# A cross-attention kernel: a new order of work in the last two batches, and sums of probabilities a step later

## The diff under test

- Steps 1 to 13: `probability_sums(b - 1)` moves from the end of a step to behind `scores(b, 0)` of the next, with a semaphore of its own (`sums_done`); ScalarE keeps the first scores before it copies the attention out; VectorE's `keep_k(n, 2)` and `keep_k(n, 3)` move ahead of additions of chunks; in step 0 a copy moves ahead of `key_variances`.
- Tail: the eight score groups of batches 14 and 15 follow each other with a key or output projection between; `scores(14, 0)` moves into step 13. Values of batch 14, its sums and the whole value projection of batch 15 follow.
- Batch 14's sums come from its probabilities by products with ones (`near_sums`), stay in PSUM, and are inverted there (`near_invert`, `near_scale`), without the way through `recip_dram`.
- The last quad's output is one product of 400 columns a piece, three head groups first (`most_out`), then the fourth (`rest_out`); each piece is stored whole.

```diff
 # TensorE
+            def near_sums():
+                pe.wait_ge(out_ready, PIECES - 1)
+                for g in range(G):
+                    for c in range(SC):
+                        for j in range(HG):
+                            at = slice(HEAD_DIM * j, HEAD_DIM * (j + 1))
+                            last = nc.tensor.matmul(near_bank[at, g * T:(g + 1) * T], ones[0:rows[c], 0:HEAD_DIM],
+                                                    far_probs[0:rows[c], g, c, j * T:(j + 1) * T],
+                                                    start=c == 0, stop=c == SC - 1)
+                last.then_inc(near_av, 1)
...
+            def most_out(m):
+                if m == 0:
+                    pe.wait_ge(attn_lo, 2 * QN)
+                    pe.wait_ge(s_kept, SC * G * B)
+                for g in range(G - 1):
+                    if m == 0:
+                        pe.wait_ge(last_lo, g + 1)
+                    split_product(piece_banks[m][:, 0:QCOLS], woh[:, g, out_columns(m)], wol[:, g, out_columns(m)],
+                                  attnTh[:, g], attnTl[:, g], g == 0, False)
+
+            def rest_out(m):
+                g = G - 1
+                if m == 0:
+                    pe.wait_ge(last_lo, G)
+                split_product(piece_banks[m][:, 0:QCOLS], woh[:, g, out_columns(m)], wol[:, g, out_columns(m)],
+                              attnTh[:, g], attnTl[:, g], False, True).then_inc(final_in_psum, 1)
...
             for b in range(LAST - 1):
                 n = b + 1
                 scores(b, 0)
+                if b >= 1:
+                    probability_sums(b - 1)
...
+                if b == LAST - 2:
+                    scores(LAST - 1, 0)
                 for g in range(G):
                     values(b, g)
-                probability_sums(b)
...
             b = LAST - 1
-            for g in range(G):
-                scores(b, g)
-                k_projection(LAST, g)
-            v_projection(LAST, 0)
-            scores(LAST, 0)
-            v_projection(LAST, 1)
-            scores(LAST, 1)
-            for g in range(G):
-                values(b, g)
-            probability_sums(b)
-            scores(LAST, 2)
-            v_projection(LAST, 2)
-            scores(LAST, 3)
-            out_projection(PIECES - 2)
-            out_projection(PIECES - 1)
-            last_values(0)
-            last_values(1)
-            last_values(2)
-            early_out(0)
-            last_values(3)
-            for m in range(1, DC):
-                early_out(m)
-            for m in range(DC):
-                last_out(m)
+            scores(b, 1)
+            probability_sums(b - 1)
+            k_projection(LAST, 0)
+            scores(b, 2)
+            k_projection(LAST, 1)
+            scores(b, 3)
+            k_projection(LAST, 2)
+            scores(LAST, 0)
+            k_projection(LAST, 3)
+            scores(LAST, 1)
+            out_projection(PIECES - 2)
+            scores(LAST, 2)
+            out_projection(PIECES - 1)
+            scores(LAST, 3)
+            for g in range(G):
+                values(b, g)
+            near_sums()
+            v_projection(LAST, 0)
+            v_projection(LAST, 1)
+            v_projection(LAST, 2)
+            for g in range(G):
+                last_values(g)
+            for m in range(DC):
+                most_out(m)
+            for m in range(DC):
+                rest_out(m)
 # ScalarE
             for b in range(LAST - 1):
                 n = b + 1
+                keep_scores(b, 0)
                 if b >= 1:
                     keep_attn(b - 1)
-                keep_scores(b, 0)
...
 # VectorE
+            def near_invert():
+                dve.wait_ge(near_av, 1)
+                nc.vector.reciprocal(recip_bc[:], near_bank[:, 0:GT]).then_inc(near_inverted, 1)
+
+            def near_scale():
+                dve.wait_ge(near_inverted, 1)
+                first = (QB - 2) * T
+                nc.vector.tensor_tensor(attnT[:, :, first:first + T],
+                                        ps_av[:, 0:GT].rearrange("p (g t) -> p g t", g=G),
+                                        recip_bc[:].rearrange("p (g t) -> p g t", g=G),
+                                        ALU.mult).then_inc(attn_scaled, 1)
...
                 if b % QB == 0 and b >= QB:
-                    keep_k(n, 2)
                     split_attn_lo(b // QB - 1, 0)
                     split_attn_lo(b // QB - 1, 1)
                 column_maximum(b, 3)
+                keep_k(n, 2)
                 add_chunks(b, 1)
-                if b % QB != 0 or b < QB:
-                    keep_k(n, 2)
                 shift(b, 3)
+                keep_k(n, 3)
                 add_chunks(b, 2)
-                keep_k(n, 3)
-                add_chunks(b, 3)
                 keep_nT_lo(b + 2, 1)
+                if b < LAST - 2:
+                    add_chunks(b, 3)
```

More of the change, by code:

```diff
@@ L155, in piece_bank @@
             return ps_w[:, 1] if u == PIECES - 1 else out_bank
-        last_probs = q_sb[:, :, 0:SC * GT].rearrange("p g (c n) -> p g c n", c=SC)
+        far_probs = q_sb[:, :, 0:SC * GT].rearrange("p g (c n) -> p g c n", c=SC)
         def probs_of(b):
-            return probs if b < LAST else last_probs
+            return far_probs if b == LAST - 1 else probs
         def k_bank(b, g):
@@ L169, in v_bank @@
                 return ps_w[:, c]
-            return ps_w[:, 1 if b == LAST and c == 1 else 2]
-        last_banks = [ps_av[:], ps_w[:, 2], ps_w[:, 0], ps_w[:, 1]]
+            if b == LAST:
+                return (ps_w[:, 2], ps_w[:, 1], ps_s[:, 0])[c]
+            return ps_w[:, 2]
+        last_banks = [ps_av[:], ps_w[:, 2], ps_w[:, 1], ps_w[:, 0]]
+        near_bank = ps_w[:, 0]
         piece_banks = [ps_s[:, m] for m in range(DC)]
@@ L208, in xattn_program @@
         partly_added, added = sem("partly_added"), sem("added")
-        shifted, probs_ready, av_done = sem("shifted"), sem("probs_ready"), sem("av_done")
+        shifted, probs_ready = sem("shifted"), sem("probs_ready")
+        av_done, sums_done = sem("av_done"), sem("sums_done")
         attn_kept, recips_ready = sem("attn_kept"), sem("recips_ready")
@@ L213, in xattn_program @@
         out_in_psum, out_ready, stored = sem("out_in_psum"), sem("out_ready"), sem("stored")
-        early_in_psum, early_ready = sem("early_in_psum"), sem("early_ready")
+        near_av, near_inverted = sem("near_av"), sem("near_inverted")
         last_av, last_inverted, last_scaled = sem("last_av"), sem("last_inverted"), sem("last_scaled")
@@ L328, in _ @@
             for b in range(B):
-                if b >= 1:
+                if 1 <= b < LAST:
                     write_recips(b - 1)
@@ L359, in _ @@
             for m in range(DC):
-                sp.wait_ge(early_ready, m + 1)
-                sp.dma_start(outT[m * P:(m + 1) * P, (QN - 1) * QCOLS:(QN - 1) * QCOLS + EARLY],
-                             x_last[:, m, 0:EARLY]).then_inc(stored, 16)
-            for m in range(DC):
                 sp.wait_ge(final_ready, m + 1)
-                sp.dma_start(outT[m * P:(m + 1) * P, QN * QCOLS - T:QN * QCOLS],
-                             x_last[:, m, EARLY:QCOLS]).then_inc(stored, 16)
-            sp.wait_ge(stored, 16 * (PIECES + 2 * DC))
+                sp.dma_start(outT[m * P:(m + 1) * P, (QN - 1) * QCOLS:QN * QCOLS], x_last[:, m]).then_inc(stored, 16)
+            sp.wait_ge(stored, 16 * (PIECES + DC))
         @block.tensor
@@ L483, in v_projection @@
                     pe.wait_ge(v_kept, SC * b)
-                elif b == LAST and c == 1:
-                    pe.wait_ge(k_kept, G * B)
                 elif b == LAST:
-                    pe.wait_ge(v_kept, SC * b + 1)
+                    if c == 1:
+                        pe.wait_ge(out_ready, PIECES)
+                    elif c == 2:
+                        pe.wait_ge(s_kept, SC * G * B)
                 else:
@@ L528, in values @@
                         h = HG * g + j
[L529 to L532, removed]
+                        last = nc.tensor.matmul(ps_av[at, g * T:(g + 1) * T],
+                                                v_sb[0:rows[c], b % 2, c, h * HEAD_DIM:(h + 1) * HEAD_DIM],
+                                                probs_of(b)[0:rows[c], g, c, j * T:(j + 1) * T],
+                                                start=c == 0, stop=c == SC - 1)
+                if g == G - 1:
+                    last.then_inc(av_done, 1)
             def probability_sums(b):
@@ L542, in probability_sums @@
                                                 start=g == 0, stop=g == G - 1)
-                last.then_inc(av_done, 1)
+                last.then_inc(sums_done, 1)
+            def near_sums():
[6 more added lines that the diff above has]
+                                                    far_probs[0:rows[c], g, c, j * T:(j + 1) * T],
+                                                    start=c == 0, stop=c == SC - 1)
```

(117 more changed lines are left out.)

## The computation

```python
# x: 16 x 100 x 512, ctx: 16 x 361 x 512, all float32; 16 heads of 32
a = layer_norm(ctx) * ln_gamma + ln_beta
Q, K, V = x @ Wq.T, a @ Wk.T, a @ Wv.T             # split into heads
scores = einsum('bhtd,bhsd->bhts', Q, K) * 32 ** -0.5
attn = softmax(where(mask, scores, -inf))           # the mask is all ones
out = einsum('bhts,bhsd->bhtd', attn, V) @ Wo.T
return x + tanh(gate) * out
```

## Where the time went without the edit

| what | value |
|---|---|
| time, median of 3 runs (lowest, highest) | 492.19 us (489.53, 492.83) |
| profiled execution: own time; span of its trace | 491.48 us; 489.7 us |
| busy in the span: TensorE, VectorE, ScalarE, GpSimd | 471.2 (96%), 395.8 (81%), 333.1 (68%), 99.1 us (20%) |
| granted TensorE clock, 440 to 460, 460 to 475, 475 to 490 us | 1.00, 0.85, 0.84 |
| TensorE busy in these stretches | 18.05 of 20, 12.27 of 15, 12.41 of 15 us |
| VectorE busy in these stretches | 17.31, 13.12, 5.57 us |

### Profiler output for the unedited kernel

How to read it: one execution, slowest core, us unless ns; L and a number is a source line. 1 busy time by engine, 2 the same in 40 slices (tenths; PEclk the granted TensorE clock), 3 DMA queues, 4 the chain that set the end, 5 groups by cost and what they waited for, 6 DMA issues and landing times.

```text
span 489.7 us, 13075 instructions
## 1 busy us (share of the span) xinstructions
PE 471.2 (96%) x5502; PEld 406.1 (83%) x5502; DVE 395.8 (81%) x665; ACT 333.1 (68%) x567; POOL 99.1 (20%) x71
## 2 busy tenths in 40 slices
PE   9999999899999898999999999999999999999978
PEld 8989887787878687888788887878888888897768
DVE  6486899587889879798969788978899697969882
ACT  4562667688786887877777887687873857556730
POOL 1000013122222131222222121213122222222410
PEclk9999999899999999999999999999999999999979
DMA  8985340322222240505041423222121404010011
GB/s 278 318 258 154 122 136 33 105 55 72 89 92 70 60 135 1 190 4 177 17 133 60 120 75 111 67 70 80 52 65 21 129 2 141 28 56 3 23 49 55
DMA packets 32755, 45.36 MB, mean 93 GB/s; under 512 B 6520, under 2 KB 24872, under 8 KB 32696
## 3 DMA queue, kind: packets, MB, share of 16 engines
q1 hardware_dynamic: 32696, 44.53, 29.8%
HBM read 40.45 MB, written 4.07 MB: 91 GB/s over the span
## 4 chain that ended last, share of the span: by engine, by line
PE 40%; DVE 34%; POOL 9%; issue 9%; ACT 5%; DMA 1%; SPq 1%; POOLq 0%; DVEq 0%; ACTq 0%
POOL maxima L930 9%; DVE probs L1121 9%; PE ps_w L372 8%; PE ps_w L373 7%; PE ps_w L374 7%; DVE maxima L1112 5%; DVE maxima L1116 5%; PE ps_s L509 4%; PE ps_av L529 3%; DVE kT L1106 2%; DVE prob_sums L1132 2%; ACT probs L752 2%; ACT ctx_sb L781 2%; PE ps_s L372 2%; PE ps_s L373 2%
## 5 line engine op out<-in xcount | busy, mean ns | idle before, releaser
L930 POOL PARTITION_ALL_REDUCE maxima<-maxima x64 | 97.1, 1517 | 349.1 <-DVE maxima L1116 348.9
L752 ACT ACTIVATE probs<-ps_s,key_all 128x400 f32<-128x400 f32 x180 | 110.2, 683 | 24.8 <-PE ps_s L509 22.8
L759 ACT ACTIVATE probs<-probs 128x1200 f32<-128x1200 f32 x60 | 72.5, 1208 | 63.2 <-DVE probs L1121 63.2
L1121 DVE TENSOR_TENSOR probs<-probs,maxima 128x1200 f32<-128x1200 f32 x60 | 84.3, 1406 | 29.6 <-POOL maxima L930 29.4
L509 PEld LDWEIGHTS ps_s<-q_sb,kT 32*128 32x128 f32 x1536 | 49.2, 188 | 17.7 <-issue 16.4
L509 PE MATMUL ps_s<-q_sb,kT 32*128 32x100 f32 x1536 | 60.0, 285 | 0.0
L1132 DVE TENSOR_TENSOR prob_sums<-prob_sums,probs 128x400 f32<-128x400 f32 x60 | 50.5, 841 | 2.1
L372 PE MATMUL ps_w<-wqh,wkh 128*128 128x362 f32 x128 | 43.9, 343 | 0.0
L1112 DVE TENSOR_TENSOR maxima<-probs 128x400 f32<-128x400 f32 x60 | 34.3, 571 | 10.7 <-ACT probs L752 10.7
L373 PE MATMUL ps_w<-wql,wkh 128*128 128x362 f32 x128 | 42.3, 330 | 0.0
L374 PE MATMUL ps_w<-wqh,wkl 128*128 128x362 f32 x128 | 41.2, 322 | 0.0
(11 more groups left out here) (173 smaller groups left out, 992.4 us busy)
## 6 DMA issues: line engine op xcount, KB each, us to landing
cT<-in_ctxT SPq DMA_DIRECT2D x32, 361.0 KB, 3.4
ctx_sb<-in_ctx SPq DMA_DIRECT2D x16, 512.0 KB, 3.9
ctx_sb<-in_ctx SPq DMA_DIRECT2D x16, 210.0 KB, 5.1
recip_bc<-recip_scratch SPq DMA_DIRECT2D x60, 50.0 KB, 1.9
std_bc<-std_scratch SPq DMA_DIRECT2D x16, 180.5 KB, 3.3
v_all<-in_xT SPq DMA_DIRECT2D x3, 800.0 KB, 8.0
x_all<-in_xT SPq DMA_DIRECT2D x12, 200.0 KB, 3.2
out_columns_dram<-x_all SPq DMA_DIRECT2D x12, 200.0 KB, 4.4
```

Source lines behind the costliest of these rows:

```text
L752: nc.scalar.activation(probs_of(b)[:, g, c].rearrange("p (j t) -> p j t", j=HG), ps_s[:, :, c * T:(c + 1) * T], ACT.Identity, bias=key_all ...
L759: nc.scalar.activation(probs_of(b)[:, g], probs_of(b)[:, g], ACT.Exp, scale=scale).then_inc(probs_ready, 1)
L930: nc.gpsimd.partition_all_reduce(rowmax[:, g % 2], colmax[:, g % 2], P, bass.bass_isa.ReduceOp.max).then_inc(rowmax_ready, 1)
L1121: nc.vector.tensor_tensor(probs_of(b)[:, g], probs_of(b)[:, g], rowmax[:, g % 2:g % 2 + 1].to_broadcast([P, SC, GT]), ALU.subtract).then_i ...
```

## Measured

Faster: a run takes 2.6% less time than it did.

| what | before | after |
|---|---|---|
| median of the runs that were compared (lowest, highest) | 490.9 us (489.53, 492.83), 4 runs | 477.0 us (476.72, 478.6), 4 runs |
| profiled execution: own time; span of its trace | 491.48; 489.7 us | 476.72; 474.9 us |
| values of batch 0, first product | 85.67 us | 85.87 us |
| values of batch 13, first product | 427.88 us | 421.63 us |

The ratio is 0.9735, 95% interval 0.9709 to 0.9762: some 13 us faster. The forecast was 484.4 us, a ratio of 0.984, with 479 us as the low end.

The account below looks back on a forecast made before the run. TensorE was taken to bound the kernel, busy 96% of the span. The terms -4.0 - 4.8 - 2.5 + 0.5 + 1.5 + 1.5 summed to -7.8 us, so 484.4 us, range 479 to 489.

Parts of the forecast that it names:

- The steps: Regular steps: waits of TensorE on kT, on additions and before the bias columns, 5.0 us, of which 4.0 counted as saved.
- three waits of TensorE in the steps: Regular steps: 2.6 us on kT, 1.1 us for probability sums, 1.3 us before step 0's bias columns.
- Keys 2: Regular steps: the bias is added sooner on VectorE, which removes 2.6 us of TensorE's waits on kT.
- The sums a step later: Regular steps: probability sums run when their additions are long done, which removes 1.1 us of TensorE's waits.
- The tail: Last two batches: savings of 4.8 and 2.5 us against losses of 0.5, 1.5 and 1.5 us; 3.8 us forecast.
- The output's saving: Last quad's output with batch 15's fourth values: 400-column products and full clock give 11.4 instead of 16.2 us, 4.8 saved.
- The two waits of 1.47 and 1.25 us: Near the end: value projection behind all scores covers the last softmax, so both waits of TensorE go, 2.5 us saved.
- Batch 14's sums from its probabilities: Tail: some 1.2 us more on TensorE than from chunk sums, partly offset by a vanished wait, 0.5 us net loss.
- eight score groups in a row: Tail: VectorE, ScalarE and TensorE loaded about equally, near 3 us a group, so some slip, 1.5 us lost.
- stores of 200 KB: End of the kernel: the last store carries 200 KB instead of 50, 1.5 us lost.
- The way to a slower kernel: Tail: score groups slip to about 4.7 us each, adding 12 us, about 496 us; slower by over 1% had chance 0.05.

## Afterwards

### Why the prediction was right in direction and wrong in size

The main cause: TensorE bounds the kernel (98% busy in the changed one), and the change takes waits, work at the low clock behind them, and narrow products from it. In the regular steps this gave 7.2 us (with the steps alone changed the kernel took 482.34 us beside 489.52): from batch 0's values to batch 13's, TensorE's waits fell from 9.9 to 3.3 us. In the last two batches it gave about 5 (484.73 us with the tail alone changed, and 5.3 us from the steps alone to both, 482.34 to 477.0). The whole change measured 0.9735 of the kernel before, with 0.9709 to 0.9762 as interval. Of the 7.4 us between the forecast 484.4 and 477.0, 3.2 are the steps (7.2 instead of 4.0), 1.5 the tail (5.3 instead of 3.8), and 2.7 the base (489.52 instead of 492.19).

**The steps: the term that failed.** The prediction added three waits of TensorE in the steps, on kT, on additions and before the bias columns, 5.0 us, and counted 4.0 of them. The steps gave 7.2 to 7.3. The three waits themselves fell by 4.4 us, so for them the 4.0 was near. What the term put at nothing, without a reason, is TensorE's waits on exponentials, the largest row of its waits, which fell from 4.7 to 2.5 us, and slow work behind a wait, 1.4 us in step 1. Together that is 8.0 us; what took 0.7 of it back was not followed.

- Step 1 shrank by 2.6 us (27.8 to 25.2), though the wait before the bias columns fell by only 1.0 us (1.33 to 0.33) and one of 0.2 us on the sums went. The rest was work at the low clock behind the wait: the first value products came every 0.43 us in the kernel before and every 0.23 in the changed one. With the copy put back behind the variances, a wait 2.1 us longer made the step 4.9 us longer, with a granted clock of 0.56 from 92 to 98 us. The Trainium skill, on the page "TensorE: Matmul & The Clock Gate", section "HAM oscillation — how this bites in real kernels", tells of a matmul kernel that waits some 3 to 5 us for data ahead of each group of products and starts each group at half speed. Here a wait of 2.44 us, shorter than those, already had such a stretch behind it; the measurement decides.
- Steps 6, 9 and 11, in which VectorE also normalises, shrank by 4.0 us together (81.5 to 77.5), where 2.6 us of waits on kT had been counted. Of the rest, 0.8 us are waits on exponentials (0.55) and on sums (0.21) at the start of step 9. With VectorE's former order of keys, additions and split in the changed kernel it took 479.3 us, 2.3 more.
- Keys 2 were said to be added sooner, but in every fourth step they now come later, behind the split of the attention: step 4 has a new wait of 0.48 us on kT.
- What a wait costs beyond its row differs: the wait that was 2.1 us longer cost 4.9, while 9.2 us more of waits on additions, none of them over 1.04 us, cost 10 (next paragraph).

**The sums a step later** were priced at the 1.1 us that TensorE waited for additions. Put back at the end of the step in the changed kernel, they cost 10 us (487.04 us), with 9.2 us more of waits on additions, in ten steps. With the new tail, all old places took 484.73 us, old sums with VectorE's new order and the earlier copy 487.04, new sums with VectorE's old order 479.3, all new 477.0. The two moves belong together: the new order puts the split of the next inputs, 0.82 us, ahead of the last additions, which at the end of step 8 raised the wait for them from 0.21 to 1.03 us, and that is a gain only where nothing waits for them.

**The tail** was forecast at 3.8 us and gave about 5. The output's saving held: 4.8 us were forecast for output and fourth values together, and they took 10.8 instead of 16.2 us, 5.4 less. The output itself measured 9.6 us where 9.3 and a wait of 1 had been expected. Put back in two parts it took 12.2 us and the kernel 479.84, so about 2.6 us of it are the width of the product; the rest of the 5.4 is low clock, which varies: with the steps alone changed, and the tail as before, this stretch took 14.6 us. The two waits of 1.47 and 1.25 us went as forecast. Batch 14's sums from its probabilities took TensorE 2.26 us, where batch 13's from sums over chunks took 0.87, near the 1.2 more that had been expected. What failed were the losses set against it: eight score groups in a row were to slip by 1.5 us, and from the third on they came every 3.03 to 3.24 us with no visible slip; stores of 200 KB were to cost 1.5 us and cost 0.7. A wait of 1.1 us on kT ahead of batch 15's value projection, also gone, was left out.

**The way to a slower kernel**, score groups of 4.7 us each, did not come: six of the eight came within 3.24 us of the one ahead, one after 4.6, and from the third to the last TensorE waited for nothing.

**The base.** The prediction started from 492.19 us; later runs of the kernel before gave 489.52 and 491.36 as medians. Its profiled execution lost more to the low clock in the tail than an execution with the same tail and nearly the same waits: from batch 14's values to the end they took 38.2 and 36.5 us. This is part of why the two traces differ by 14.8 us and the medians beside each other by 13.9 (490.9 to 477.0).

Not settled: how much of the 5 us of the tail belongs to the order of work and how much to batch 14's sums taken in place; no run separates them. Nor does one separate the keys from the split in VectorE's new order, and what took the waits on exponentials away is open.

### What to carry to other kernels

On the engine that bounds, price a wait by its row and, where the granted clock falls behind it, by the stretch up to where its products run at full spacing again; and read every row of that view, not only those that a change seems to aim at. When two moves shift work past each other on one engine, ask what the displaced work releases, and test them together and apart: the new order on VectorE was a gain of 2.3 us with the sums a step later, and with the sums at the end of the step a loss. A product of 100 columns came every 0.11 us and one of 400 every 0.18, so one pass of 400 columns took 9.6 us where 300 and 100 took 12.2, even though the first of the two passes filled a wait of 0.3 us.

### What the runs showed of the hardware

- The clock's fall behind a wait has no fixed price. The old tail's waits of 1.47 and 1.25 us were followed by a granted clock of 0.54 over five microseconds in one execution. Waits of 1.44 and 1.25 us in the same tail were followed by 1.00 in another, where it fell to 0.57 only from 475 us on, though TensorE had been busy without a wait since 463. A wait of 2.07 us on exponentials in step 3's values had 1.00 over the six microseconds behind it in the changed kernel and 0.72 with the copy of step 0 put back.
- Spacing of products at full clock with 128 x 128 weights: 0.11 us for 100 columns, 0.14 for 300, 0.18 for 400, 0.23 for 512. A quarter of the columns costs six tenths of the time of 400. The Trainium skill says on the page "TensorE: Matmul & The Clock Gate", section "Back-to-back issue gap", that the spacing is set by the weight load and the product together; the 100-column row is in line with that, though no run here takes the two apart.
- VectorE's reciprocal of 400 columns took 2.65 us, of 100 columns 0.78, while a multiplication of 400 columns takes 0.57; the long one lay behind the value projection, and TensorE did not wait for it here.
